# Scores of a recommendation tower's attention taken in batches of four sets, with five kept relu sets and the tower weights loaded at the end

## The diff under test

TensorE takes the scores of all four sets of a block in one batch, behind the first A part of the next block, where it took two sets at a time behind every second set's A part. Five relu sets are kept where three were, for which `w1`, `w2` and `result` lose their own room: they lie in parts of `fields`, `emb` and `fm`, and `w1` and `w2` are loaded once block 53 has been summed, which is at the beginning of the last block. `emb` has 13 blocks where it had 14. The loops of TensorE, ScalarE and VectorE are written by block, with a new order of `high`, relu, product and remainder, and VectorE's sum over `w1` comes behind the loop.

```diff
@@ -36,9 +36,10 @@
     KEPT = FIELDS - 1
     HALF = 2 * PAIRS
     CHUNK = HALF // 3
-    X_RING, SPLIT_RING, FM_RING = 3, 3, 3
-    FIELD_RING, EMB_RING, EMB_SEMS = 12, 14, 4
+    X_RING, SPLIT_RING, FM_RING = 3, 3, 5
+    FIELD_RING, EMB_RING, EMB_SEMS = 12, 13, 4
     GATHER_AHEAD = 3
+    FREED = 53
     FINAL_LAG = 10
     SIDE_COPIES = 3
     MOVING = GROUPS * FIELDS
@@ -74,17 +75,22 @@
         attn_w_high = sb("attn_w_high", [P, GNN], fp32r)
         attn_w_low = sb("attn_w_low", [P, GNN], fp32r)
         attn_bias = sb("attn_bias", [P, 1])
-        w1 = sb("w1", [P, 3, HIDDEN1])
-        w2 = sb("w2", [P, HIDDEN1 // P, HIDDEN2])
         w3 = sb("w3", [P, HIDDEN2 // P])
         b1 = sb("b1", [P, HIDDEN1 // P])
         b2 = sb("b2", [P, HIDDEN2 // P])
         neg_max = sb("neg_max", [P, 2])
         total = sb("total", [P, 3])
-        result = sb("result", [1, BATCH])
+
+
+        at = FREED % FIELD_RING
+        w1 = fields[:, at - 1:at + 1, :, :].rearrange("p n b j -> p (n b j)")[:, 0:3 * HIDDEN1].rearrange(
+            "p (k n) -> p k n", k=3)
+        at = FREED % EMB_RING
+        w2 = emb[:, at - 1:at + 1, :, :].rearrange("p n v d -> p (n v d)").rearrange("p (k n) -> p k n", n=HIDDEN2)
 
         x_flat = x[:, :, :].rearrange("p s n -> p (s n)")
         h1 = x_flat[:, 0:4 * BATCH].rearrange("p (m b) -> p m b", m=4)
+        result = fm[0:1, 0, 0:BATCH]
         h2 = x_flat[:, 4 * BATCH:6 * BATCH].rearrange("p (m b) -> p m b", m=2)
 
         main_psum = ctx.enter_context(nc.psum_tensor("main_psum", [P, 6, 512], fp32))
@@ -156,9 +162,9 @@
         def side_block(m):
             return m + 1 if m + 1 < BLOCKS else None
 
-        def last_tile(e):
-
-            return e // TSETS + 1 if e % TSETS == 0 and e // TSETS + 1 < TILES else None
+        def last_tile(s):
+
+            return s // TSETS + 1 if s % TSETS == 2 and s // TSETS + 1 < TILES else None
 
         def side_final(m):
             return m - FINAL_LAG if m >= FINAL_LAG else None
@@ -200,13 +206,14 @@
             sp.dma_start(attn_w[:, :], attn_w_t).then_inc(consts_loaded, 16)
             sp.dma_start(attn_bias[:, :], attn_b).then_inc(consts_loaded, 16)
             sp.dma_start(gnn[:, :], gnn_t).then_inc(consts_loaded, 16)
-            sp.dma_start(w1[:, :, :], w_top1.rearrange("(k p) n -> p k n", p=P)).then_inc(tower_loaded, 16)
-            sp.dma_start(w2[:, :, :], w_top2.rearrange("(k p) n -> p k n", p=P)).then_inc(tower_loaded, 16)
             sp.dma_start(w3[:, :], w_top3).then_inc(tower_loaded, 16)
             sp.dma_start(b1[:, :], b_top1).then_inc(tower_loaded, 16)
             sp.dma_start(b2[:, :], b_top2).then_inc(tower_loaded, 16)
+            sp.wait_ge(final_multiplied, FREED + 1)
+            sp.dma_start(w1, w_top1.rearrange("(k p) n -> p k n", p=P)).then_inc(tower_loaded, 16)
+            sp.dma_start(w2, w_top2.rearrange("(k p) n -> p k n", p=P)).then_inc(tower_loaded, 16)
             sp.wait_ge(layer_copied, len(TOWER_JOBS))
-            sp.dma_start(out.rearrange("b o -> o b"), result[:, :]).then_inc(stored, 16)
+            sp.dma_start(out.rearrange("b o -> o b"), result).then_inc(stored, 16)
             sp.wait_ge(stored, 16)
 
         @block.gpsimd
@@ -398,27 +405,30 @@
             remainder(0)
             wrap_first(2)
             wrap_first(3)
+            for n in range(BLOCKS):
+                T, s = n // TBLOCKS, BSETS * n
+                new_tile = n % TBLOCKS == 0 and T >= 1
+                product(s + 2)
+                if n > 0:
+                    side_sums(n)
+                    remainder(s)
+                product(s + 3)
+                remainder(s + 1)
+                if n % TBLOCKS == 1 and T >= 1:
+                    softmax_turn(T - 1)
+                remainder(s + 2)
+                if new_tile:
+                    softmax_max(T - 1)
+                if s + 4 < SETS:
+                    product(s + 4)
+                remainder(s + 3)
+                if new_tile:
+                    softmax_norm(T - 1)
+                if s + 5 < SETS:
+                    product(s + 5)
+            T = TILES - 1
             dve.wait_ge(tower_loaded, 80)
             nc.vector.tensor_tensor(w1[:, 0, :], w1[:, 0, :], w1[:, 2, :], ALU.add).then_inc(w1_summed, 1)
-            for e in range(0, SETS, 2):
-                T, t = e // TSETS, e % TSETS
-                if e + 2 < SETS:
-                    product(e + 2)
-                m = side_before(e)
-                if m is not None:
-                    side_sums(m)
-                if e + 3 < SETS:
-                    product(e + 3)
-                if t == 0 and T >= 1:
-                    softmax_max(T - 1)
-                remainder(e + 1)
-                if e + 2 < SETS:
-                    remainder(e + 2)
-                if t == 0 and T >= 1:
-                    softmax_norm(T - 1)
-                if t == 2 and T >= 1:
-                    softmax_turn(T - 1)
-            T = TILES - 1
             side_sums(BLOCKS)
             side_sums(BLOCKS + 1)
             softmax_max(T)
...
@@ -502,23 +512,30 @@
             copy_first(2)
             copy_first(3)
             act.wait_ge(consts_loaded, 48)
-            for e in range(0, SETS, 2):
-                T, t = e // TSETS, e % TSETS
-                if e > 0:
-                    relu("B", e - 1)
-                make_high(e + 1)
-                m = side_before(e)
-                if m is not None:
-                    copy_side(m)
-                relu("A", e)
-                if e + 2 < SETS:
-                    make_high(e + 2)
-                if t == 0 and T >= 1:
+            for n in range(BLOCKS):
+                T, s = n // TBLOCKS, BSETS * n
+                if n > 0:
+                    relu("B", s - 1)
+                    make_high(s)
+                    copy_side(n)
+                make_high(s + 1)
+                relu("A", s)
+                make_high(s + 2)
+                relu("B", s)
+                if n % TBLOCKS == 0 and T >= 1:
                     exponentials(T - 1)
-                relu("B", e)
-                relu("A", e + 1)
-                if last_tile(e) is not None:
-                    copy_last(last_tile(e), scores_psum[:, 1, 0:P])
+                if n > 0:
+                    make_high(s + 3)
+                relu("A", s + 1)
+                relu("B", s + 1)
+                if n == 0:
+                    copy_side(0)
+                    make_high(s + 3)
+                relu("A", s + 2)
+                if last_tile(s + 2) is not None:
+                    copy_last(last_tile(s + 2), scores_psum[:, 1, 0:P])
+                relu("B", s + 2)
+                relu("A", s + 3)
             relu("B", SETS - 1)
             exponentials(TILES - 1)
             act.wait_ge(tower_loaded, 80)
@@ -616,24 +633,22 @@
                 nc.tensor.transpose(bank[:, 0:P], emb[:, 0, v, :], ident[:, :]).then_inc(first_filled, 1)
             pe.wait_ge(consts_loaded, 48)
             pe.wait_ge(attn_w_split, 2)
-            for e in range(0, SETS, 2):
-                m = side_before(e)
+            for s in range(SETS):
+                m = side_before(s)
                 if m is not None:
                     side(m)
-                main_a(e)
-                if e > 0:
-                    score(e - 2)
-                    score(e - 1)
-                main_b(e)
-                main_a(e + 1)
-                if last_tile(e) is not None:
-                    wait(pe, exp_done, e // TSETS)
-                    transpose_last(last_tile(e), scores_psum[:, 1, 0:P])
-                main_b(e + 1)
+                main_a(s)
+                if s % BSETS == 0 and s > 0:
+                    for k in range(s - BSETS, s):
+                        score(k)
+                if last_tile(s) is not None:
+                    wait(pe, exp_done, s // TSETS)
+                    transpose_last(last_tile(s), scores_psum[:, 1, 0:P])
+                main_b(s)
             side(BLOCKS)
             side(BLOCKS + 1)
-            score(SETS - 2)
-            score(SETS - 1)
+            for k in range(SETS - BSETS, SETS):
+                score(k)
 
             def tower(job):
                 cols, layer, m = TOWER_JOBS[job]
```

More of the change, by code:

```diff
@@ L490, in tower @@
                 if layer == 2:
-                    nc.scalar.activation(result[0:1, cols], main_psum[0:1, job % TOWER_BANKS, 0:width],
+                    nc.scalar.activation(result[:, cols], main_psum[0:1, job % TOWER_BANKS, 0:width],
                                          ACT.Copy).then_inc(layer_copied, 1)
```

## What the kernel has to compute

```python
e = stack([tbl_f[ids[:, f]] for f in range(33)], axis=1)
row, col = np.triu_indices(33, k=1)
inner = e[:, row] * e[:, col]                                  # 1024 x 528 x 128
fm = relu(einsum('bpd,ad->bpa', inner, attn_W) + attn_b)
scores = einsum('ba,bpa->bp', gnn_feature, fm)
attn = softmax(scores, axis=1)
attn_output = einsum('bp,bpd->bd', attn, inner) * 100.0
h = concatenate([gnn_feature, attn_output, gnn_feature], axis=1)
h = maximum(h @ W_top1 + b_top1, 0.0)
h = maximum(h @ W_top2 + b_top2, 0.0)
y = h @ W_top3
```

## The kernel as it stood

| | us |
|---|---|
| Time, median of 3 runs (1294.04 to 1294.91) | 1294.67 |
| Profiled execution: its own time | 1294.92 |
| Its span | 1293.1 |
| TensorE busy | 1246.0 (96%) |
| VectorE busy | 1061.4 (82%) |
| ScalarE busy | 904.2 (70%) |
| GpSimd busy | 655.6 (51%) |
| One product (L323), mean | 2.413 |
| One remainder (L330), mean | 1.353 |
| One relu of a half set (L445), mean | 1.141 |
| One `high` (L453), mean | 1.077 |
| Exponentials of the last tile, in the chain of waits (L482) | 0.76 + 0.23 |
| VectorE's sum over w1 at the start (L402) | 0.68 |

### Profiler output for the unedited kernel

The page is one execution under the profiler, slowest core; times in us unless marked ns, Lnnn a source line. Parts: engine busy times, 40 slices in busy tenths (PEclk is TensorE's granted clock), DMA queues, the critical chain, the costliest instruction groups (busy, mean ns, idle before and its releaser), DMA issues.

```text
span 1293.1 us, 21899 instructions
## 1 busy us (share of the span) xinstructions
PE 1246.0 (96%) x8820; PEld 878.7 (68%) x8820; DVE 1061.4 (82%) x725; ACT 904.2 (70%) x1007; POOL 655.6 (51%) x432
## 2 busy tenths in 40 slices
PE   4999999999999999999999999999999999999998
PEld 2666666777667776777667677677766777677765
DVE  5877788888988889888898889988898888988843
ACT  4777776777777777777767777677777777777752
POOL 7845448345475446744475533944546544651010
PEclk9999999999999999999999999999999999999999
DMA  3100000000000000000000000000000000000000
GB/s 92 28 18 15 15 13 18 13 15 17 9 20 18 14 13 11 22 13 17 17 11 18 15 13 15 15 15 15 17 10 17 17 13 13 10 21 6 1 1 1
DMA packets 10628, 20.76 MB, mean 16 GB/s; under 512 B 5025, under 2 KB 5793, under 8 KB 10530
## 3 DMA queue, kind: packets, MB, share of 16 engines
q0 software_dynamic: 8448, 17.32, 5.2%
q1 hardware_dynamic: 2082, 2.05, 0.5%
HBM read 19.34 MB, written 0.00 MB: 15 GB/s over the span
## 4 chain that ended last, share of the span: by engine, by line
PE 83%; DVE 7%; issue 5%; ACT 3%; DMA 1%; POOL 1%; POOLq 0%; DVEq 0%; SPq 0%; ACTq 0%
PE main_psum L548 32%; PE scores_psum L579 16%; PE main_psum L564 10%; PE main_psum L566 9%; PE main_psum L565 9%; PE main_psum L591 4%; DVE x L323 4%; DVE low L330 3%; PE main_psum L605 2%; ACT fm L445 2%; PE main_psum L650 2%; ACT weights L482 1%; POOL diag L261 0%; DMA emb<-table,index 0%; DVE neg_max L355 0%
## 5 line engine op out<-in xcount | busy, mean ns | idle before, releaser
L445 ACT ACTIVATE fm<-main_psum,attn_bias 128x1056 f32<-128x1056 f32 x512 | 582.7, 1141 | 313.4 <-PE main_psum L566 209.7
L323 DVE TENSOR_TENSOR x<-fields 128x2112 f32<-128x2112 f32 x256 | 616.5, 2413 | 158.4 <-PE main_psum L548 152.9
L216 POOL DMA_INDIRECT emb<-table,index x256 | 488.8, 1909 | 69.5 <-issue 61.1
L548 PE MATMUL main_psum<-x,attn_w 128*128 128x352 f32 x1536 | 508.6, 467 | 10.4 <-ACT fm L445 7.6
L548 PEld LDWEIGHTS main_psum<-x,attn_w 128*128 128x128 f32 x1536 | 279.2, 190 | 130.4 <-ACT fm L445 10.6
L330 DVE TENSOR_TENSOR low<-x,high 128x1056 fp32r<-128x1056 f32 x256 | 336.3, 1353 | 4.2 <-ACT high L453 4.2
L564 PE MATMUL main_psum<-high,attn_w_high 128*128 128x352 f32 x768 | 292.2, 381 | 21.5 <-DVE low L330 19.6
L453 ACT ACTIVATE high<-x 128x1056 fp32r<-128x1056 f32 x256 | 275.7, 1077 | 22.9 <-DVE x L323 22.9
L579 PE MATMUL scores_psum<-fm,gnn_col 128*32 128x264 f32 x4096 | 254.4, 389 | 0.0
L566 PE MATMUL main_psum<-low,attn_w_high 128*128 128x352 f32 x768 | 250.2, 326 | 0.0
L565 PE MATMUL main_psum<-high,attn_w_low 128*128 128x352 f32 x768 | 249.6, 325 | 0.0
(11 more groups left out here) (52 smaller groups left out, 303.5 us busy)
## 6 DMA issues: line engine op xcount, KB each, us to landing
emb<-table,index POOLq DMA_INDIRECT x256, 3.6
w<-w_top SPq DMA_DIRECT2D x1, 768.0 KB
gnn<-gnn_t SPq DMA_DIRECT2D x1, 512.0 KB, 3.7
w<-w_top SPq DMA_DIRECT2D x1, 512.0 KB
ids_raw<-ids_cols SPq DMA_DIRECT2D x1, 132.0 KB, 2.1
last_emb<-table,index POOLq DMA_INDIRECT x8, 4.5
attn_w<-attn_w_t SPq DMA_DIRECT2D x1, 64.0 KB, 2.0
base<-table_base SPq DMA_DIRECT2D x1, 1.0 KB, 1.9
```

Source lines behind the costliest of these rows:

```text
L216: nc.gpsimd.indirect_dma_start(out=emb[:, n % EMB_RING, v, :], out_offset=None, in_=table, in_offset=bass.IndirectOffsetOnAxis(ap=index[:, ...
L323: nc.vector.tensor_tensor(x[:, s % X_RING, :].rearrange("p (g k i) -> p g k i", g=GROUPS, k=SHIFTS), left, right, ALU.mult).then_inc(produ ...
L445: nc.scalar.activation(fm[:, s % FM_RING, HALF * part:HALF * (part + 1)].rearrange("p (c n) -> p c n", c=3), main_psum[:, at:at + 3, 0:CHU ...
L548: last = nc.tensor.matmul(main_psum[:, at + c, 0:CHUNK], attn_w[:, :], x[:, s % X_RING, CHUNK * c:CHUNK * (c + 1)], start=True, stop=True)
```

## A guess before measuring

The prediction took TensorE, 96% busy, to bound the kernel: 1294.7 - 20 (fewer batches) - 1.5 (start) + 4 (waits) = 1277 us, 8 times in 10 between 1268 and 1290; faster 0.83, within 0.2% 0.05, slower 0.12.

## Measured

The edit cost 2.1% of the run time.

| | before | after |
|---|---|---|
| Time, median of 6 runs (lowest to highest) | 1294.28 us (1292.37 to 1294.91) | 1322.18 us (1314.51 to 1325.30) |
| Ratio after to before, 95% interval | | 1.0206 (1.0179 to 1.0234) |
| Profiled execution: its own time, its span | 1294.92, 1293.1 | 1316.91, 1315.1 |
| Mean granted TensorE clock in it | 0.997 | 0.988 |
| TensorE, VectorE, ScalarE, GpSimd busy | 1246.0, 1061.4, 904.2, 655.6 us | 1249.3, 1071.5, 898.9, 596.5 us |

The change makes the kernel 2.1% slower, and its time spreads over 11 us where it spread over 2.5.

What follows compares the result with a forecast made beforehand.

Steps and rivals of the forecast that it cites:

- The waits that come back: TensorE: waits for low as before, 14.1 us in the middle 900 us; new waits for ScalarE, put at 4 us.
- Entering and leaving one batch of scores: TensorE's switch between A parts and scores: about 0.32 us per batch, batches from 128 to 64, so 20 us less.
- ScalarE's relu, `high`, relu behind the scores: ScalarE's order behind the scores: about 3.2 us, must end before A(s+2), 3.23 us after B(s); just fits.
- The exponentials: At a tile's seven turns, exponentials (1.0 us) come between ScalarE's steps, losing the full microsecond: 7 us or less, put at 4.
- The start: Kernel start: first rows gathered without tower weights beside them, and sum over w1 moved away: 1 to 2 us less.
- The weights of the tower: Near the kernel's end: asked for one block before it, they have over 15 us to land and should cost nothing.
- The strongest way to slower: ScalarE's and VectorE's chains overrun the tighter block: 64 x 0.4 + 14 = 40 us against 20, near 1313; slower overall 0.12.

## Afterwards

### Why the prediction was wrong

I forecast 1277 us, 1.4% faster; the kernel took 1322.2 us, 2.1% slower. **The main cause is that GpSimd's copies into `diag`, the spread softmax weights that TensorE's weighted sums read, begin 9 us later in the second block of each tile (10.6 us into it where it was 1.7), so that TensorE waits for them at the third block, 3.6 to 6.8 us, and runs at 1.2 GHz behind the wait.** Shown: with the ring of 14 places in `emb` and the early turn of the weights put back, and everything else of the change kept, the kernel took 1285.5 us, 37 us less and 10 us less than the kernel before, and the third block fell from 24.2 us and more to 18.7. (A tile is 128 rows, a block 16 of them, and `emb` holds the gathered rows of 13 or 14 blocks.) In the two profiled runs, 22 us apart, the seven third blocks are 40.7 us longer and the seven first ones 4.3; the second ones are 16.3 us shorter and the time to the second tile is 6.5 us shorter.

- **The waits that come back: those of TensorE for VectorE as before, and 4 us for ScalarE at the turns of a tile.** This step failed, by a wait that had no term in the sum: that for GpSimd's `diag`, 29.6 us, and the slower clock behind it. I counted ScalarE's and VectorE's waits and never asked what the two small parts of the diff, 13 places for 14 and the turn in the next block, did to GpSimd. Its idle time looked like room: in the profile before, it waited 424 us for the scores. That idle time was its lead. With 13 places its largest wait, 463 us, is that for the weighted sum one block later, and the four gathers that stand ahead of the copies wait with it. Either part alone makes `diag` late: with only the turn of the weights put back the kernel took 1327.6 us, with only the 14 places put back 1313.6. In the trace after, the seven third blocks exceed a steady one by 42.4 us, of which 29.6 are the waits; most of the rest is the clock, as a third block whose wait was filled took 22.7 us in place of 24.2. With the wait partly filled with matmuls the kernel took 1314.7 us at a clock of 0.996 to 0.997 in four of five runs, where it had 0.986 to 0.990, so some 7 us of the loss are the clock's by this run, and in the profiled run no more than the 12.8 us that its third blocks have beyond their waits.
- **Entering and leaving one batch of scores costs 0.12 + 0.20 us, 20 us in all for 64 batches fewer.** The 0.20 us of leaving was right. The 0.12 was misread: an A part, the fp32 multiplication of a set's first half, takes 1.88 us and not 1.77 where its PSUM banks are freed at the last moment, with scores behind it or not, and batches of four have three such A parts in a block where batches of two had two. Four sets took 3.70 us, not 3.84. Without the wait of the next point a block would have gained 0.20 + 0.14 - 0.11 = 0.23 us, 15 us in all.
- **ScalarE's relu, `high`, relu behind the scores just fits ahead of the A part after next.** It missed by 0.16 us in every block: I put the chain at 3.2 us against 3.23, and it took 3.2, but it starts 0.2 us after the end of the B part, the fp32r products of the second half (309.38 against 309.18 in one block). With that `high` (ScalarE's fp32r copy of a set's second half) cut to 64 columns the steady block fell from 18.70 to 18.53 us and the kernel from 1322.2 to 1307.5. Together with the point before, the steady block gained 0.06 us in place of 0.32: 4 us in place of 20. So the gain was mis-sized too: with the 14 places and the early turn put back the kernel still took 1285.5 us, 8 more than the forecast.
- **The exponentials cost the tile's first block a microsecond.** The first block rose from 19.13 to 19.81 us, 5 us over seven tiles, where I had put 4. The mechanism was right: with the `high` in this chain cut short the first block fell to 18.98. The second block gave back 1.8 us in a typical tile, 16.3 us in all seven; a likely reason is that GpSimd's copies, which slow VectorE, start only 10.6 us into it; I hadn't seen that either. With the copies back at its start it took 20.3 us, so they account for about two fifths of it, and the rest stays open.
- **The start.** TensorE's first wait for gathered rows fell from 10.2 to 7.3 us, 2.9 us where I had put 1 to 2; that the tower's weights no longer come beside them is the likely reason, and wasn't tried by itself. The start holds more than that: the second tile began at 163.1 us where it had been 169.6, but at 162.0 to 167.7 in the variants, some of which wait 4.6 us for the next block's rows and some not, for a reason that no run shows. The weights of the tower cost nothing, as I said: VectorE takes the sum over w1 at 1258.90 us in the trace after, right behind its last remainder, without a wait.
- **The strongest way to slower, ScalarE's chain at 0.4 us per block and VectorE's at the turn of a tile.** The first is real at 0.16 us; of the second there was less than before (TensorE's waits for `low` of 5.8 us in all, against 19.6). Its price of 1313 us came near the measured 1322, but from the wrong engines: that was luck. The chance of 0.12 for slower was too low for a change that touches the order of four engines.

### What to carry to other kernels

When a ring gets shorter or a step moves by one stage, follow it to every engine that it releases, the idle ones first: an engine that waits half of its time may be a whole stage ahead, and the change may spend just that lead. Two delays of the same work hide each other; put back one at a time, neither shows what both are worth (5 us more, 9 us less, and 37 us less together), so look in the trace for what the start of the late work waited for in each variant. And before batching work on the bounding engine, add up what the feeding engine must do in the stretch between two batches, with its starting delay, against that stretch alone and not against the mean.

### What the runs showed of the hardware

- A wait of 3.8 us of TensorE inside a kernel that is otherwise 95% busy was followed by stretches with a granted clock of 0.71 and 0.50 (1.2 GHz), and the third blocks with such a wait were 1.6 to 1.8 us longer than a steady block and the wait together. One 0.4 us long, behind 3.6 us of matmuls whose results nobody reads, left the clock at 1.00.
- GpSimd's copies and VectorE's operations with two tensors slow each other: a product of 2.36 us took 4.24 beside the copies, and the four copies, which took 8.2 us at the end of the kernel with VectorE idle, took 12.3 to 15.4 us in the various kernels beside its work. The Trainium skill, "GPSIMD Engine Reference", section "1. Specifications", states that GpSimd's SBUF interfaces are shared with VectorE and that VectorE's instructions with two SBUF inputs contend for them. The trace agrees, with these numbers.
- An A part whose bank was freed less than 0.1 us ahead of it took 1.88 us, one whose bank had been free for long 1.77. What in the engine takes the 0.11 us isn't shown.
